# Routed expert stage: adds made in the output tensor, and the order of ScalarE's work in one-tile blocks

**Profile.** One profiled execution on the slowest core, in us unless ns is written; L12 is line 12 of the kernel. 1 busy time (PEld: TensorE's weight loads), 2 busy tenths in 40 slices (PEclk: granted clock), 3 DMA queues, 4 the chain that ended last, 5 costly groups with the idle time before them and its releaser, 6 DMA issues. The chain is left out here.

```text
span 2257.6 us, 45539 instructions
## 1 busy us (share of the span) xinstructions
PE 2017.2 (89%) x18280; PEld 1526.5 (68%) x18280; DVE 1587.0 (70%) x2971; ACT 1219.6 (54%) x2421; POOL 283.8 (13%) x293
## 2 busy tenths in 40 slices
PE   7978999899899899789888999989989888999997
PEld 4644458677655587566656667768665666989986
DVE  5756667667556798788867788876476666767764
ACT  2326664544466444556555476575478722566663
POOL 0010000011210000001010000000100013333432
PEclk9999999899999999899999999999989977999998
DMA  3020010100110000200010000010200023676664
GB/s 123 23 68 23 14 45 1 38 1 1 43 39 2 35 1 5 70 1 1 1 52 32 10 10 8 0 38 1 75 1 2 7 75 136 210 230 215 211 213 133
DMA packets 58340, 123.81 MB, mean 55 GB/s; under 512 B 12744, under 2 KB 41161, under 8 KB 57993
## 3 DMA queue, kind: packets, MB, share of 16 engines
q1 hardware_dynamic: 50666, 110.96, 14.8%
q0 software_dynamic: 7488, 10.23, 2.2%
HBM read 107.87 MB, written 14.88 MB: 54 GB/s over the span
## 5 line engine op out<-in xcount | busy, mean ns | idle before, releaser
L4523 DVE TENSOR_TENSOR ffn_wl<-ffn_fresh,ffn_wh 128x1792 fp32r<-128x1792 f32 x69 | 138.9, 2023 | 40.5 <-ACT ffn_wh L4353 40.5
L268 PE MATMUL ps<-ffn_xh,ffn_wh 128*128 128x256 f32 x448 | 132.2, 295 | 16.2 <-DVE ffn_wl L4523 14.7
L216 POOL TENSOR_TENSOR all_rstd<-all_mv,all_cst 128x4 f32<-128x4 f32 x40 | 9.0, 225 | 1044.8 <-DVE all_mv L194 1044.8
L1984 DVE SCALAR_TENSOR_TENSOR attn_xc<-attn_cx,all_w,attn_xc 128x512 f32<-128x512 f32 (+1 forms) x144 | 107.1, 749 | 43.7 <-ACT attn_xc L1835 40.2
L268 PE MATMUL ps<-ffn_xh,ffn_wl 128*128 128x256 f32 x448 | 130.2, 291 | 0.0
L268 PE MATMUL ps<-ffn_xl,ffn_wh 128*128 128x256 f32 x448 | 130.2, 291 | 0.0
L4353 ACT ACTIVATE ffn_wh<-ffn_fresh 128x1792 fp32r<-128x1792 f32 x69 | 116.4, 1696 | 20.3 <-DMA ffn_fresh<-in_l3f_w 20.3
L3040 ACT ACTIVATE xattn_sc<-xattn_sc,xattn_mx 128x128 f32<-128x128 f32 x256 | 98.9, 395 | 16.3 <-DVE xattn_mx L3138 16.3
L268 PEld LDWEIGHTS ps<-ffn_xh,ffn_wh 128*128 128x128 f32 x448 | 89.4, 200 | 17.8 <-DVE ffn_wl L4523 16.1
L2014 DVE TENSOR_TENSOR attn_e<-attn_e,all_w 128x1024 f32<-128x1024 f32 (+1 forms) x80 | 86.6, 1116 | 17.6 <-ACT attn_e L1868 16.3
L4340 POOL DMA_INDIRECT x_acc<-ffn_y,ffn_row_i x39 | 71.0, 1821 | 208.1 <-ACT ffn_y L4382 170.5
(11 more groups left out here) (519 smaller groups left out, 6093.5 us busy)
## 6 DMA issues: line engine op xcount, KB each, us to landing
ffn_fresh<-in_l3f_w SPq DMA_DIRECT2D x69, 896.0 KB, 5.0
all_w<-in_ctxT SPq DMA_DIRECT2D x12, 512.0 KB, 5.9
all_w<-in_ctx SPq DMA_DIRECT2D x8, 512.0 KB, 6.8
all_x<-in_x_rows SPq DMA_DIRECT2D x4, 512.0 KB, 7.6
all_x<-x_seq SPq DMA_DIRECT2D x4, 512.0 KB, 6.5
all_w<-in_l2x_o SPq DMA_DIRECT2D x1, 2048.0 KB, 10.8
xattn_ctxT<-in_ctxT SPq DMA_DIRECT2D x4, 512.0 KB, 3.7
all_w<-in_l2f_up SPq DMA_DIRECT2D x1, 2048.0 KB, 12.1
```

The lines of the kernel that those rows point to most:

```text
L268: last = pe.matmul(out, a, b, start=start and n == 0, stop=stop and n == 2)
L1984: ins = dve.scalar_tensor_tensor(out, cx[0:n, c % 2, :, j:j + P], tap, out, ALU.mult, ALU.add)
L4523: dve.tensor_tensor(wl[:, j % 2, piece(q)], fresh[:, piece(q)], wh[:, j % 2, piece(q)].bitcast(F32), ALU.subtract).then_inc(low_ready.sem, 1)
```

**Starting point.**

| what | value |
|---|---|
| time, median of 3 runs | 2256.03 us (2255.39 to 2257.76) |
| profiled execution: time / span | 2259.44 us / 2257.6 us |
| busy over the span: PE / DVE / ACT / POOL | 89% / 70% / 54% / 13% |
| granted TensorE clock, mean of the execution | 0.945 |
| granted clock, 1900 to 1960 us and then by 50 us to 2210 us | 1.00, 1.00, 0.97, 0.97, 0.93, 0.97 |
| the copy `out_x<-x_acc`, issue to landing | 8.3 us |
| the last add `x_acc<-ffn_y`, issue to landing | 3.8 us |

**Reference program.**

```python
def _L3_ffn_ref(hidden_states, gate_w, w1, w2, w3):   # HIDDEN 256, INTER 896, 8 experts
    ...
    probs = jax.nn.softmax(router_logits.astype(jnp.float32), axis=-1)
    top_w, top_i = jax.lax.top_k(probs, TOP_K)        # TOP_K = 2
    top_w = top_w / jnp.sum(top_w, axis=-1, keepdims=True)
    ...
    for e in range(E):
        h = jax.nn.silu(x @ w1[e].T) * (x @ w3[e].T)
        out = out + w_dense[:, e:e + 1] * (h @ w2[e].T)

x = x + _L3_ffn_ref(_layernorm(x, axis=-1), L3_ffn_gate_w, L3_ffn_w1, L3_ffn_w2, L3_ffn_w3)
```

**Patch.** The stage's running sum `x_acc` becomes the output tensor itself, which gets 128 more rows (one more batch, cut off on return); the copy at the end and its signal go. In an S block, ScalarE's work is put in another order: in the second unit it rounds piece 1 of the next block before it copies the second output tile of the block before, and piece 2 after it.

```diff
@@ -4303,8 +4302,6 @@
             after(sp)
             sp.wait_ge(*added(0, 16 * TILES))
-            sp.dma_start(k.final, acc[0:ROWS, :].rearrange("(a r) d -> a (r d)", r=P // 8)).then_inc(copied_out.sem, 16)
-            sp.wait_ge(*copied_out(0, 16))
@@ -4393,14 +4390,15 @@
                 if u == 1 and j >= 1 and not after_single:
                     outputs(j - 1, 0)
-                if blocks.single(j) and u == 1:
-                    outputs(j - 1, 1)
                 if u == blocks.turn_at(j) and j + 1 < BLOCKS:
                     inputs(j + 1)
                 if blocks.single(j):
-                    for q in ((0,), (1, 2))[u]:
+                    if j + 1 < BLOCKS:
+                        split(j + 1, u)
+                    if u == 1:
+                        outputs(j - 1, 1)
                         if j + 1 < BLOCKS:
-                            split(j + 1, q)
+                            split(j + 1, 2)
@@ -4704,7 +4702,7 @@
-        k.x_acc = nc.dram_tensor("x_acc", (ROWS + P, D), F32, kind="Internal").ap()
+        k.x_acc = out.rearrange("b p d -> (b p) d")
@@ -4713,7 +4711,6 @@
-        k.final = out.rearrange("b p d -> b (p d)").rearrange("b (q n) -> (b q) n", q=8)
@@ -4755,7 +4752,7 @@
-    out = nc.dram_tensor("out_x", (BATCH, P, D), F32, kind="ExternalOutput").ap()
+    out = nc.dram_tensor("out_x", (BATCH + 1, P, D), F32, kind="ExternalOutput").ap()
...
-    return r.results[0]["out_x"]
+    return r.results[0]["out_x"][:BATCH]
```

More of the change, by code:

```diff
@@ L4272, in phase_ffn3 @@
     added = Signal(k, "added")
-    copied_out = Signal(k, "copied_out")
     def piece(q):
```

**Forecast.** TensorE was taken to set the pace in the routed stage; 2256.0 - 14.7 - 8.0 - 8.3 = 2225.0 us, or 2233 if the clock still drops; predicted 2226 us, range 2219 to 2236.

**Outcome.** New time over old: 0.9886, so faster.

The changed kernel took 2231.74 us (median of 4 runs, 2229.07 to 2235.83) against 2255.71 us before: ratio 0.9886, 95% interval 0.986 to 0.9912. The profiled execution's span is 2228.8 us, against 2257.6.

What follows compares the result with a forecast made beforehand.

Steps and rivals of the forecast that it cites:

- TensorE's waits for the second weight piece: Routed stage, one-tile blocks with a successor: six waits for VectorE's low weight part should go, -14.7 us.
- a granted clock that was near 1.2 GHz shortly after TensorE's restarts: Routed stage, four 50 us stretches below 1.00: if the clock drops follow from idle time, they go too, -8.0 us.
- Being slower through a clock held low under the denser load: Routed stage: clock held at 1.2 GHz for some 75 us more, costing 37 us, about 2262 us; slower given 0.02.
- The missed term: the copy at the end: End of the kernel: with adds made in the output itself, the copy falls away, about -8.3 us, its time to landing.

**Why the prediction held, and the term of it that missed.**

The measured 2231.74 us lie inside the predicted range of 2219 to 2236 us; the predicted 2226 us were 5.7 us too low, and one term explains that: 6.4 of the 31.0 us that the prediction's sum took off were not there to be saved.

**Main cause: TensorE's waits for the second weight piece are gone.** In a one-tile block ScalarE used to wait for TensorE's second output tile before it rounded the next block's second piece (piece 1, counted from 0). It now rounds first. In the block looked at, VectorE's low part is ready at 2172.56 us and TensorE's first product with that piece starts at 2172.99 us, 0.4 us later; the six waits of 14.7 us in all fell to nothing. With the new order alone, the adds and the copy left as they were, the routed stage up to the last add took 326.9 us in place of 350.2, the same as in the changed kernel; that kernel took 0.991 of the time before, the changed kernel 0.9886.

**The clock came back with the waits.** The prediction took off 8.0 us more for a granted clock that was near 1.2 GHz shortly after TensorE's restarts. In the changed kernel the clock is 1.00 (2.4 GHz) from 1956 to 2206 us, and 14.7 + 8.0 = 22.7 us is close to the 23.3 us that the stage lost. That the idle time was the reason, and not the stage's load, was shown by filling the six waits with matmuls of no use: weights came no earlier, the clock stayed at 1.00, and the stage was 6.1 us shorter. The Trainium skill, page "TensorE: Matmul & The Clock Gate", section "What's actually happening", says that TensorE's clock is throttled by default and that activity releases it. The trace agrees, with 0.51 after an idle time of 2.45 us and 1.00 where matmuls filled it. Yet after the first of the six waits, also of 2.45 us, the clock stayed at 1.00, so the loss belongs to the other five.

**Being slower through a clock held low under the denser load did not happen**: TensorE was busy 49.6 to 49.8 of every 50 us at a granted clock of 1.00. The length of 75 us that the prediction gave this case came from no row.

**The missed term: the copy at the end.** The prediction took off the copy's whole 8.3 us, from issue to landing, as if nothing ran beside it. From the issue of the last add to the end of the span it took 12.5 us before and 10.6 us after: 1.9 us. When GpSimd leaves the block it runs a drain of 6.425 us, and the other engines wait for it before the program ends. Before, drain and copy began together, at 2249.1 and 2248.96 us, and the copy ended last; with the copy gone the drain is the longest thing left. 8.3 - 1.9 = 6.4 us is that drain. With 1.9 in place of 8.3 the prediction's own sum would have been 2256.0 - 14.7 - 8.0 - 1.9 = 2231.4 us. That this comes within 0.3 us of the measured time is partly luck: the stages ahead, which the change does not touch, differ by 3.6 us between the two profiled executions. With the adds made into the output alone, in the old order, the end took the same 10.6 us; and with GpSimd's wait for the last landing left out of the changed kernel the drain ran beside that landing and the end took 8.3 us. The trace of the kernel before had the drain in it, under the line of the block, but the chain of waits and the busy times don't count it.

**What to carry to other kernels.**

When two things run side by side at the end of a program, taking one away saves only its lead over the other: before pricing a removed transfer, list everything that starts with it, the block's closing instructions included. An engine that works in order and prepares data for the engine that sets the pace should not wait for that engine's output ahead of that preparation; look for an idle time on it just before work that is already possible. A short wait of TensorE may cost more than its length (here five of six did), so look at the granted clock after each and add that.

**What the runs showed of the hardware.**

- GpSimd's drain at the end of the routed block took 6.425 us in five executions, whether or not a 2 MB copy ran beside it. Where GpSimd did not wait for the landing of its last add, the drain ended 6.4 us after the issue of that add was over. At the ends of the other stages of the changed kernel it took 0.6 to 2.5 us (1.1 us at 70.5, 866.1 and 1849.8 us, 2.5 us at 314.5 us). What it does in that time, and whether it grows with the gathers and adds that GpSimd issued, was not tried.
- The other engines' drains at the end of the routed block of the changed kernel took 7 ns on SyncE, 0.5 us on ScalarE, 0.6 us on VectorE and 1.3 us on TensorE. The Trainium skill, page "VectorE: DVE Perf Modes", section "The DRAIN you can't avoid", speaks of constant drains of about 12 ns on all engines, from the runtime's preamble and postamble. Only SyncE's is of that size here, and no run shows whether the drains at the end of a block are of that kind.
- Filling six idle times with 13.9 us of matmuls of no use made the kernel faster, 2252.53 us against 2263.03, ratio 0.996 (interval 0.9936 to 0.9983).
